# Expert stage: the 128-token turn of the SiLU product moved from TensorE to 32x32 block transposes on VectorE

**Profile.** One profiled execution on the slowest core, in us unless ns is written; L12 is line 12 of the kernel. 1 busy time (PEld: TensorE's weight loads), 2 busy tenths in 40 slices (PEclk: granted clock), 3 DMA queues, 4 the chain that ended last, 5 costly groups with the idle time before them and its releaser, 6 DMA issues.

```text
span 5573.7 us, 148198 instructions
## 1 busy us (share of the span) xinstructions
PE 5338.1 (96%) x39556; PEld 4864.5 (87%) x39557; DVE 2176.1 (39%) x5031; ACT 1947.1 (35%) x3966; POOL 3190.3 (57%) x2320
## 2 busy tenths in 40 slices
PE   7999999999949999999999999999999999999998
PEld 6888888888849999999999999999999999999998
DVE  5777777777752222222222222222222222222222
ACT  3333333333313333333333333333333333333333
POOL 4677776777755555545555555555555555555554
PEclk9999999999969999999999999999999999999999
DMA  2111011111114555555555555555555555555554
GB/s 83 36 36 33 28 36 36 36 36 36 32 62 103 116 115 109 107 124 108 117 113 111 114 116 109 105 121 111 106 122 110 107 122 109 108 107 123 109 110 104
DMA packets 258622, 505.27 MB, mean 91 GB/s; under 512 B 118434, under 2 KB 118691, under 8 KB 249700
## 3 DMA queue, kind: packets, MB, share of 16 engines
q0 software_dynamic: 138640, 287.15, 28.6%
q1 hardware_dynamic: 119764, 214.89, 11.8%
HBM read 320.40 MB, written 181.48 MB: 90 GB/s over the span
## 4 chain that ended last, share of the span: by engine, by line
PE 68%; DMA 1%; issue 0%; POOL 0%; POOLq 0%; ACT 0%; ACTq 0%; SPq 0%; DVE 0%
PE bank L1603 21%; PE bank L1605 20%; PE bank L1604 20%; PE bank L1597 4%; PE bank L1624 3%; DMA out<-y,slot_b 1%; DMA slot_b<-slots 0%; DMA raw<-in_w_experts 0%; POOL wlo L1401 0%; DMA xg<-h_rows,slot_b 0%; POOL out L1494 0%; POOLq L1501 0%; ACT whi L1529 0%; DVE wlo L1401 0%; ACTq L1536 0%
## 5 line engine op out<-in xcount | busy, mean ns | idle before, releaser
L1603 PE MATMUL bank<-whi,xhi 128*128 x4352 | 1514.4, 348 | 16.3 <-issue 9.5
L1604 PE MATMUL bank<-wlo,xhi 128*128 x4352 | 1467.6, 337 | 0.0
L1605 PE MATMUL bank<-whi,xlo 128*128 x4352 | 1467.4, 337 | 0.0
L1494 POOL DMA_INDIRECT out<-y,slot_b x544 | 859.6, 1580 | 923.1 <-DMA out<-y,slot_b 675.3
L1487 POOL DMA_INDIRECT xg<-h_rows,slot_b x549 | 545.2, 993 | 883.8 <-DMA slot_b<-slots 294.8
L1416 DVE TENSOR_TENSOR hm<-sg,bank 128x384 f32<-128x384 f32 x544 | 301.5, 554 | 1617.4 <-ACT sg L1555 1617.4
L1603 PEld LDWEIGHTS bank<-whi,xhi 128*128 128x128 f32 x4352 | 817.5, 188 | 40.7 <-issue 39.8
L1604 PEld LDWEIGHTS bank<-wlo,xhi 128*128 128x128 f32 x4352 | 818.5, 188 | 0.0
L1605 PEld LDWEIGHTS bank<-whi,xlo 128*128 128x128 f32 x4352 | 816.6, 188 | 0.0
L1421 DVE TENSOR_TENSOR hlo<-bank,hhi 128x384 fp32r<-128x384 f32 x544 | 303.4, 558 | 1306.2 <-ACT hhi L1560 1306.2
L1566 ACT ACTIVATE y<-bank,slot_b 128x512 f32<-128x512 f32 x544 | 374.4, 688 | 1109.6 <-PE bank L1605 977.8
(11 more groups left out here) (213 smaller groups left out, 7543.1 us busy)
## 6 DMA issues: line engine op xcount, KB each, us to landing
raw<-in_w_experts SPq DMA_DIRECT2D x66, 2304.0 KB, 10.1
x<-in_x SPq DMA_DIRECT2D x66, 256.0 KB, 2.7
out<-x SPq DMA_DIRECT2D x64, 256.0 KB, 4.1
h_rows<-h SPq DMA_DIRECT2D x64, 256.0 KB, 2.0
slot_b<-slots SPq DMA_DIRECT2D x549, 1.0 KB, 1.7
xg<-h_rows,slot_b POOLq DMA_INDIRECT x549, 3.9
out<-y,slot_b POOLq DMA_INDIRECT x544, 4.8
slots<-pay,posi POOLq DMA_INDIRECT x512, 2.1
```

What stands on the lines that cost most here:

```text
L1494: pool.indirect_dma_start(out_d, bass.IndirectOffsetOnAxis(ap=slot_b[:, j, 0:1], axis=0), y[:, j % 4, :], None, compute_op=ALU.add).then_i ...
L1603: nc.tensor.matmul(out, hi, w_hi[:, bass.ds(at, width)], start=start, stop=False)
L1604: nc.tensor.matmul(out, hi, w_lo[:, bass.ds(at, width)], start=False, stop=False)
L1605: return nc.tensor.matmul(out, lo, w_hi[:, bass.ds(at, width)], start=False, stop=stop)
```

**Timings so far.**

| what | value |
|---|---|
| median of 3 runs | 5569.84 us (5568.28 to 5572.82) |
| profiled execution: time, span | 5575.74 us, 5573.7 us |
| busy share PE, DVE, ACT, POOL | 96%, 39%, 35%, 57% |
| granted TensorE clock, mean | 0.981 |
| busy in 2000 to 5560 us (3560 us): PE, DVE, ACT, POOL | 3544.15, 886.98, 1276.28, 1885.55 us |

**Task.**

```python
# L0_attn: delta-rule attention over x (4 x 2048 tokens, 512 wide), then a layer norm; the change does not touch it.
# L0_ffn: mixture of E = 64 experts, TOP_K = 8, F = 384
logits = x @ gate_w.T
scores = softmax(logits); topk_w, topk_ids = top_k(scores, 8)
...
g = ragged_dot(sorted_tokens, swapaxes(w_gate, 1, 2), group_sizes)
u = ragged_dot(sorted_tokens, swapaxes(w_up, 1, 2), group_sizes)
h = silu(g) * u
out = ragged_dot(h, swapaxes(w_down, 1, 2), group_sizes)
y = (unsorted.reshape(B * S, TOP_K, D) * topk_w[..., None]).sum(axis=1)
```

**Change tried.** TensorE's three transposes of `hm` per tile and their PSUM bank go. VectorE instead turns `hm` (in SBUF) with 16 instructions per tile into a new SBUF buffer `hT`: each takes 32 partitions x 96 columns and turns three 32x32 blocks, written to another group of 32 partitions. They stand behind `low_x(t + 1)` in VectorE's program. `high_h` and `low_h` read `hT` instead of the bank. The order of the hidden units over partitions and column blocks is thereby another one, and the rows of the down weights are laid out on the host to match.

```diff
-        xT_b, hT_b = psum[4], psum[5]
+        xT_b = psum[4]
+        hT = sb("hT", [P, 2, F])
...
             def hidden(t, j):
                 dve.wait_ge(silu_d, t + 1)
-                need(dve, HT_p, t - 1)
                 dve.tensor_tensor(hm[:, j % 2, :], sg[:, j % 2, :], up_b[j % 2][:, 0:F], ALU.mult).then_inc(hm_d, 1)
+
+            def turn_h(t, j):
+                dve.wait_ge(hm_d, t + 1)
+                for q in range(QUADS):                       # QUADS = P // 32
+                    there = slice(32 * q, 32 * q + 32)
+                    for c in range(QUADS):
+                        here = slice(32 * c, 32 * c + 32)
+                        last = dve.transpose(hT[there, j % 2, :].rearrange("p (k n) -> p k n", k=FC)[:, :, here],
+                                             hm[here, j % 2, 32 * FC * q:32 * FC * (q + 1)].rearrange("p (k n) -> p k n", k=FC))
+                last.then_inc(hT_d, 1)
...
-                dve.tensor_tensor(hlo[:, j % 2, :], hT_b[:, 0:F], hhi[:, j % 2, :].bitcast(F32), ALU.subtract).then_inc(hlo_d, 1)
+                dve.tensor_tensor(hlo[:, j % 2, :], hT[:, j % 2, :], hhi[:, j % 2, :].bitcast(F32), ALU.subtract).then_inc(hlo_d, 1)
...
             def step(t, j):                                  # VectorE
                 hidden(t, j)
                 low_x(t + 1, j + 1)
+                turn_h(t, j)
                 low_h(t, j)
...
             def high_h(t, j):                                # ScalarE
-                act.wait_ge(HT_p, t + 1)
+                act.wait_ge(hT_d, t + 1)
                 need(act, D_p, t - 1)
-                act.activation(hhi[:, j % 2, :], hT_b[:, 0:F], ACT.Copy).then_inc(hhi_d, 1)
+                act.activation(hhi[:, j % 2, :], hT[:, j % 2, :], ACT.Copy).then_inc(hhi_d, 1)
...
-            def transpose_hidden(t, j):                      # TensorE
-                pe.wait_ge(hm_d, t + 1)
-                need(pe, hlo_d, t)
-                for c in range(FC):
-                    last = nc.tensor.transpose(hT_b[:, c * P:(c + 1) * P], hm[:, j % 2, c * P:(c + 1) * P], ident)
-                last.then_inc(HT_p, 1)
...
                 if not is_first(t):
                     down(t - 1, j - 1)
-                transpose_hidden(t, j)
...
-    def expert_columns(w):
+    def expert_columns(w, quads=False):
...
+        if quads:
+            w = w.reshape(e, P // 32, i // P, 32, o).transpose(0, 2, 1, 3, 4)
```

More of the change, by code:

```diff
@@ L1323, in experts @@
     LATER = 7
+    QUADS = P // 32
     assert AHEAD + 1 < LATER < GROUP
@@ L1356, in experts @@
         added = sems("added", GROUP)
-        (XT_p, xhi_d, xlo_d, GU_p, silu_d, hm_d, HT_p, hhi_d, hlo_d, D_p, y_d) = (
-            sem("moe_" + m) for m in "XT_p xhi_d xlo_d GU_p silu_d hm_d HT_p hhi_d hlo_d D_p y_d".split())
+        (XT_p, xhi_d, xlo_d, GU_p, silu_d, hm_d, hT_d, hhi_d, hlo_d, D_p, y_d) = (
+            sem("moe_" + m) for m in "XT_p xhi_d xlo_d GU_p silu_d hm_d hT_d hhi_d hlo_d D_p y_d".split())
         def field(t, f):
@@ L1660, in columns @@
         return np.ascontiguousarray(w.T.reshape(-1, P, w.shape[0]).transpose(1, 0, 2))
-    def expert_columns(w):
+    def expert_columns(w, quads=False):
         w = np.asarray(w)
         e, o, i = w.shape
-        return w.transpose(0, 2, 1).reshape(e, i // P, P, o).transpose(0, 2, 1, 3).reshape(e, P, i // P * o)
+        w = w.transpose(0, 2, 1)
+        if quads:
+            w = w.reshape(e, P // 32, i // P, 32, o).transpose(0, 2, 1, 3, 4)
+        return w.reshape(e, i // P, P, o).transpose(0, 2, 1, 3).reshape(e, P, i // P * o)
     arrays = {
@@ L1675 @@
         "w_route": columns(L0_ffn_gate_w),
-        "w_experts": np.concatenate([expert_columns(w) for w in (L0_ffn_w_gate, L0_ffn_w_up, L0_ffn_w_down)], axis=2),
+        "w_experts": np.concatenate([expert_columns(L0_ffn_w_gate), expert_columns(L0_ffn_w_up), expert_columns(L0_ffn_w_down, True)],
+                                    axis=2),
     }
```

**Outcome.** Slower: a run takes 3.2% more time than it did.

The changed kernel takes 5750.84 us (5744.36 to 5754.94), against 5571.33 us before in the same set of runs: a ratio of 1.032, 95% interval 1.0303 to 1.0338. The change makes the kernel 3.2% slower.

A forecast was written before the change was run, and what follows sets the result against it. The prediction took TensorE to bound the expert stage: 180 us gained from its removed transposes, less 55 us for changes of expert and GpSimd's scatters, net 125 us, giving 5445 us, range 5405 to 5525.

The forecast's parts named there:

- VectorE is fast enough: VectorE's turn in each tile: 96-column transposes at 0.19 us, about 3.0 us for 16; VectorE works 4.9 of 6.8 us.
- In ordinary steps the gain stays whole: Steps without an expert change: low hidden part ready near 3010.2, before down is due about 3011.3, so nothing is lost.
- its other side: VectorE's turn: non-overlapping transposes of 0.27 us or more, turn over 4.3 us, down late every step, near 5640 us; slower 0.12.
- A change of expert costs 0.6 to 0.8 us: At the 64 expert changes: ScalarE's weights' copy makes SiLU 1.3 us late against 0.7 us slack; 40 to 50 us in all.
- Taking TensorE's three transposes off is worth 180 us: TensorE in the expert stage: removing the SiLU product's three turns saves 0.33 us in each of 544 steps, 180 us.
- GpSimd's chain of scatters may give back 10 us: GpSimd's scatters in the expert stage: their chain may take another 10 us off the gain.

**Why the prediction was wrong.**

The prediction was 5445 us, and 125 us faster; the kernel became 180 us slower. **The main cause: the turn on VectorE takes 4.51 us per tile.** With the same sixteen transposes kept in their own group of 32 partitions it took 3.03 us and the kernel 5584 us instead of 5751; with one transpose in their place, 5578 us. Of the 177 us between the two traces some 162 are lost in the five steps from each change of expert on, where the late turn holds up ScalarE's copy of the next weights and SiLU behind it.

- *VectorE is fast enough: sixteen transposes start 0.19 us after one another, 3.0 us in all.* This step failed. The estimate came from two neighbouring instructions on all 128 partitions, which overlapped. Here each instruction reads from another group of 32 partitions than the one before, and this keeps them from overlapping: they start 0.28 us apart. In the run that took only the crossing away, the instructions that stay in the group of the one before start 0.16 to 0.21 us after it, and those that change it 0.24 us, after it has ended. The Trainium skill, "VectorE: DVE Perf Modes", section "Two Vector instructions with no wait between them", gives a model by which an instruction is held until all earlier ones have finished if an input or its output starts in another such group than the last one read or written in that memory; the 4.51 and 3.03 us agree.
- *In ordinary steps the gain stays whole, since the low hidden part comes in time.* It comes too late in more than half of them: away from the changes of expert TensorE waited 0.25 us before down on the mean, and such steps took 7.22 us, against 7.16 before. With the turn at 3.03 us they took 6.73 us. The prediction named this as its other side (0.27 us a transpose, 5640 us) and gave slower 0.12; the transposes took 0.269 us, and the kernel 111 us more than that.
- *A change of expert costs 0.6 to 0.8 us, as SiLU waits behind the copy of the next weights.* The mechanism was right, the size was not: 2.5 us over five steps of the kernel before, in the main because the turn ends 1.5 us later than thought and the copy begins behind it. With ScalarE's copies in the loop cut to an eighth the kernel took 5613 us, 138 us or 2.2 us a change less. With the sixteen kept in their own group and written to PSUM, a turn of 3.12 us, a change cost 1.1 us (five steps of 34.74 us against 5 x 6.735).
- *Taking TensorE's three transposes off is worth 180 us.* It is worth more, 218 us, but only in a run with one transpose into PSUM in place of the sixteen in which GpSimd's low weights were cut to an eighth as well (5348 us).
- *GpSimd's chain of scatters may give back 10 us.* It takes back nearly all of the gain, and this is the second step that failed. With the sixteen kept in their own group and `hT` in PSUM, where the turn took 3.12 us and the low part's subtraction always 0.56 us, the kernel took 5564 us, 0.2% under before: even a turn of the predicted length would not have brought 125 us. GpSimd issues each scatter after the one before has landed, with the gathers and the low weights between, 7.13 us a tile on the mean; TensorE's 7.16 us hid it. With the low weights cut to an eighth the kernel before took 5569 us, no change, so there TensorE was the limit, by a hair.
- *Not foreseen:* hT's move from PSUM to SBUF gives the low part's subtraction two SBUF inputs, and it then waits for GpSimd's subtraction. In the changed kernel it probably costs little, as this subtraction was only 16 us too long in all in 2000 to 5540 us; no run shows its price there. With one transpose in place of the sixteen it was 309 us too long, and `hT` in a PSUM bank gained only 16 us against a single run (5578 to 5562), as GpSimd's chain was the limit by then.

**What to carry to other kernels.**

Price a split instruction by a row with the same split: here the distance of two instructions on 128 partitions gave 3.0 us for sixteen that took 4.51 as they hop between groups of 32. Before counting a gain on an engine that is 99% busy, work out the period of every other engine's in-order loop, its waits for landed transfers included: here one that is 57% busy lay less than 1% under the limit. When work moves behind another engine, look at what stands behind it in that engine's and the next engine's program: here a weights' copy behind it made SiLU late, which cost most of the time.

**What the runs showed of the hardware that wasn't expected.**

- A transpose of 32 x 96 single-precision elements starts 0.28 us after the last if it crosses groups of partitions; sixteen of which only four change the group take 3.03 us in place of 4.51, and there those that stay in the group start 0.16 to 0.21 us after the last. Into PSUM one takes 289 ns instead of 269. One of 128 x 384 takes 568 ns.
- A VectorE subtraction from SBUF and SBUF, 0.56 us long, took up to 7.06 us while GpSimd subtracted from SBUF; from PSUM and SBUF, in the kernel before, never over 0.56 us.
- Transfers of 1 KB, 1.7 us to landing by the median, kept GpSimd waiting up to 10.4 us while 2304 KB of weights were loaded.
